# A gated attention and mixture-of-experts kernel: another order of work in its opening, in the last tiles of attention and in the first expert

**Trace summary.** One profiled execution on the slowest core, in us unless ns is written; L12 is line 12 of the kernel. 1 busy time (PEld: TensorE's weight loads), 2 busy tenths in 40 slices (PEclk: granted clock), 3 DMA queues, 4 the chain that ended last, 5 costly groups with the idle time before them and its releaser, 6 DMA issues.

```text
span 1870.4 us, 37004 instructions
## 1 busy us (share of the span) xinstructions
PE 1792.6 (96%) x12929; PEld 1310.5 (70%) x12993; DVE 1452.6 (78%) x2529; ACT 1230.9 (66%) x1795; POOL 1064.5 (57%) x817
## 2 busy tenths in 40 slices
PE   7999986499999999999999999999999999999997
PEld 3656655377777777777777777777777777777775
DVE  3989997677777777777777777777777777777772
ACT  4989984466666666666666666666666666666662
POOL 1000000766666666666666666666666666666651
PEclk9999996799999999999999999999999999999998
DMA  6577763499999999999999999999999999999992
GB/s 222 201 236 255 254 218 146 156 311 303 301 300 300 301 302 299 302 301 300 301 299 302 302 302 299 301 302 301 300 300 302 300 301 301 302 299 301 301 288 46
DMA packets 92232, 516.96 MB, mean 276 GB/s; under 512 B 17056, under 2 KB 19616, under 8 KB 67744
## 3 DMA queue, kind: packets, MB, share of 16 engines
q1 hardware_dynamic: 46304, 357.59, 48.7%
q0 software_dynamic: 43008, 151.04, 35.0%
q10 hardware_dynamic: 2880, 7.87, 1.5%
HBM read 409.21 MB, written 107.22 MB: 276 GB/s over the span
## 4 chain that ended last, share of the span: by engine, by line
PE 89%; DVE 5%; issue 2%; ACT 1%; POOL 1%; DMA 1%; SPq 0%; POOLq 0%; DVEq 0%; ACTq 0%
PE ps_gu L476 53%; PE ps_d L485 26%; PE ps_s L395 4%; PE ps_l L413 2%; PE ps_j L384 2%; PE ps_t L405 1%; POOL xg L1085 1%; DVE zb L750 1%; DVE xb L906 1%; DVE zb L778 1%; DMA xb<-in_x 0%; PE ps_w L428 0%; PE ps_t L384 0%; DVE at L812 0%; ACT hT L579 0%
## 5 line engine op out<-in xcount | busy, mean ns | idle before, releaser
L1085 POOL DMA_INDIRECT xg<-h_rows,g_idx x512 | 727.8, 1421 | 191.0 <-issue 137.1
L476 PE MATMUL ps_gu<-xT,split_g 128*128 128x256 bf16 x4608 | 536.9, 273 | 24.1 <-DVE xT L980 24.1
L476 PE MATMUL ps_gu<-xT,split_u 128*128 128x256 bf16 x4608 | 534.9, 273 | 0.0
L476 PEld LDWEIGHTS ps_gu<-xT,split_g 128*128 128x128 bf16 x4608 | 452.0, 98 | 91.0 <-issue 24.3
L485 PE MATMUL ps_d<-split_d,act 128*128 128x512 bf16 x2240 | 494.0, 379 | 5.5 <-DVE act L969 2.2
L476 PEld LDWEIGHTS ps_gu<-xT,split_u 128*128 128x128 bf16 x4608 | 451.2, 98 | 52.5
L485 PEld LDWEIGHTS ps_d<-split_d,act 128*128 128x128 bf16 x2304 | 225.3, 98 | 260.6 <-issue 2.3
L684 ACT ACTIVATE ob<-ps_d,wcol 128x512 f32<-128x512 f32 x256 | 171.3, 687 | 345.2 <-PE ps_d L485 345.2
L1105 POOL DMA_INDIRECT out<-ob,s_idx x128 | 205.2, 1603 | 299.6 <-ACT ob L684 217.6
L975 DVE STREAM_TRANSPOSE xt<-xg 128x512 f32<-128x512 f32 x256 | 166.5, 689 | 162.6 <-DMA xg<-h_rows,g_idx 162.6
L959 DVE TENSOR_TENSOR split_d<-raw_d,split_d 128x1536 bf16<-128x1536 f32 x128 | 219.3, 1755 | 74.1 <-ACT split_d L661 74.1
(11 more groups left out here) (96 smaller groups left out, 1372.4 us busy)
## 6 DMA issues: line engine op xcount, KB each, us to landing
raw_d<-in_wd SPq DMA_DIRECT2D x63, 1536.0 KB
raw_g<-in_wg SPq DMA_DIRECT2D x62, 1536.0 KB
raw_u<-in_wu SPq DMA_DIRECT2D x62, 1536.0 KB
h_rows<-hrow SPq DMA_DIRECT2D x34, 640.0 KB, 3.5
xb<-in_x SPq DMA_DIRECT2D x32, 512.0 KB, 4.5
out<-xb SPq DMA_DIRECT2D x32, 512.0 KB, 3.2
xg<-h_rows,g_idx POOLq DMA_INDIRECT x512
ctx_sb<-in_ctxT SPq DMA_DIRECT2D x4, 1024.0 KB, 6.2
```

Of the source, the lines that this page charges most:

```text
L476: mm = pe.matmul(ps_gu[m][:, t, :], w[:, wi, k, m * P:(m + 1) * P], xT[u][:, k, xi, :], start=(k == 0 and (wi, xi) == (0, 0)), stop=(k == ...
L1085: p.indirect_dma_start(out=xg[u][:, g, :], out_offset=None, in_=h_rows, in_offset=bass.IndirectOffsetOnAxis(ap=g_idx[u][:, g:g + 1].bitcas ...
```

**Starting point.**

| | us |
|---|---|
| median of 3 runs | 1872.34 (1871.48 to 1873.27) |
| the profiled execution, its time | 1872.16 |
| its span | 1870.4 |

**Computes.**

```python
x = x + tanh(g_xattn[0]) * xattn(ctx, ctx, mask, key_mask, layernorm(x), Wq, bq, Wk, bk)
x = x + tanh(g_ffn[0])   * moe(layernorm(x), gate_w, wg, wu, wd)
# xattn: qp = ctx Wq' + bq; kp = ctx Wk' + bk; s = (qp kp') / 16 * layernorm(x); masked; softmax(s)
# moe: 64 experts, top 8 of softmax(x gate_w'), weights normalised over the 8;
#      each expert takes its first 256 tokens in token order:
#      out = (silu(inp wg) * (inp wu)) wd, 1024 -> 384 -> 1024, added back by weight
```

**Modification.** It touches three places and leaves the loop over the experts as it is, but for the numbers in its waits.

Opening: PE runs 56 bf16 matmuls of 128 columns on a tile of ones ahead of the first projection, which waits for the key weight and half a context; the other small loads are issued by ACT, which also loads its function table with a small Exp on the ones. The chunks are ordered by half of the context; masks are loaded in two parts. Row sums and squares of tiles 0 to 2 are threaded between the copies on ACT, the masks between other steps on DVE. The first chunk of batch 1 moves into the loop, which projects chunk g in place of g+1.

Last tiles: the loops end at tile 30, and the rest is written out on each engine: turns of a tile ahead of places, groups of idle matmuls (12, 8, 8, 24) between, x1 and the bias of tile 31 ahead of routing steps of earlier tiles on DVE, and on ACT the products of tiles 29 and 30 (`place_tokens`) and the last three row shares (`row_shares`).

Hand-over: the table is made in fp32; four fp32 matmuls with a matrix `spread` (one operation on POOL in the opening) copy it to the partitions that need it, into a PSUM bank of its own, and one DVE operation makes the first expert's index, another the piece table. POOL gathers expert 0 from that index, each of the eight gathers with its own semaphore; DVE turns each 32 rows when they land, ACT and DVE split them (`first_high_part`, `first_low_part`) between the weights' parts. PE runs ten bf16 matmuls of 256 columns after each of turns 4 to 7. `first_expert` on DVE does both down parts, then expert 1's weights around the three activations, then expert 1's turns; ACT loads its Silu table ahead of the first weights.

```diff
-        CHUNKS = [(1, 0, 0), (1, 0, 1), (1, 1, 0), (1, 1, 1), (0, 0, 0), (0, 1, 0), (0, 0, 1), (0, 1, 1)]
+        CHUNKS = [(1, 0, 0), (1, 1, 0), (0, 0, 0), (0, 1, 0), (1, 0, 1), (1, 1, 1), (0, 0, 1), (0, 1, 1)]
...
-                sp.dma_start(ctx_sb[b % 2][:], ctxT[b]).then_inc(ctx_loaded[b % 2], 16)
+                for n in range(2):
+                    cols = slice(n * NH, (n + 1) * NH)
+                    sp.dma_start(ctx_sb[b % 2][:, :, cols], ctxT[b, :, :, cols]).then_inc(ctx_loaded[b % 2][n], 16)
...
-            sp.dma_start(w_qk[:, 1], wkT).then_inc(w_loaded, 16)
-            sp.dma_start(b_qk[:, 1], bkT).then_inc(w_loaded, 16)
+            def load_mask(js):
+                sp.dma_start(mask_u8[:, js], mask[js.start * P:js.stop * P].rearrange("(j p) s -> p j s", p=P)).then_inc(mask_loaded[js.start // 2], 16)
+
+            sp.dma_start(w_qk[:, 1], wkT).then_inc(wk_loaded, 16)
             load_ctx(0)
-            sp.dma_start(w_qk[:, 0], wqT).then_inc(w_loaded, 16)
-            sp.dma_start(b_qk[:, 0], bqT).then_inc(w_loaded, 16)
             load_x(0)
-            sp.dma_start(gates[:, 0:1], g_x.partition_broadcast(P)).then_inc(gates_loaded, 16)
-            sp.dma_start(gates[:, 1:2], g_f.partition_broadcast(P)).then_inc(gates_loaded, 16)
-            load_kpm(0)
-            sp.dma_start(mask_u8, mask.rearrange("(j p) s -> p j s", p=P)).then_inc(mask_loaded, 16)
+            load_mask(slice(0, 2))
             load_x(1)
+            load_mask(slice(2, TB))
...
-                pe.wait_ge(ctx_loaded[b % 2], 16 * (b // 2 + 1))
+                pe.wait_ge(ctx_loaded[b % 2][n], 16 * (b // 2 + 1))
...
-            pe.wait_ge(w_loaded, 16 * 4)
+            pe.wait_ge(consts_made, 1)
+            for _ in range(WARM):
+                pe.matmul(ps_w[:, 0], ones[:], ones[:], start=True, stop=True)
+            pe.wait_ge(wk_loaded, 16)
             for i in range(6):
+                if i == 2:
+                    pe.wait_ge(wq_loaded, 16)
                 project(0, i)
...
-            project(1, 0)
-            for g in range(N + 4):
-                if 2 <= g < N + 2:
+            for g in range(N - 1):
+                if g >= 2:
                     positions(g - 2)
                 if g >= 4:
                     places(g - 4)
-                if 1 <= g <= N:
+                if g >= 1:
                     turn_h(g - 1)
-                if g + 1 + TB < N:
-                    project((g + 1) // TB + 1, (g + 1) % TB)
-                if 1 <= g <= N:
+                if g + TB < N:
+                    project(g // TB + 1, g % TB)
+                if g >= 1:
                     logits(g - 1)
                 if g + 2 < N:
                     scores(g + 2)
-                if g == N + 1:
-                    counts()
+
+            def idle_turns(n):
+
+                for _ in range(n):
+                    pe.matmul(ps_j[:, 0:P], ones[:], ones[:], start=True, stop=True)
+
+            pe.wait_ge(proj_out, 8 * B)
+            positions(N - 3)
+            turn_h(N - 2)
+            places(N - 5)
+            idle_turns(12)
+            logits(N - 2)
+            turn_h(N - 1)
+            places(N - 4)
+            positions(N - 2)
+            idle_turns(8)
+            logits(N - 1)
+            places(N - 3)
+            positions(N - 1)
+            counts()
+            idle_turns(8)
+            places(N - 2)
+            idle_turns(24)
+            places(N - 1)
+            pe.wait_ge(spread_made, 1)
+            pe.wait_ge(pos_used, N)
+            pe.wait_ge(table_made, 1)
+            for a in range(QS):
+                mm = pe.matmul(ps_x[:, a].rearrange("p h e -> p (h e)"), spread[:, a], table_f[:].rearrange("p h e -> p (h e)"),
+                               start=True, stop=True)
+            mm.then_inc(spread_done, 1)
...
-                            pe.wait_ge(xT_out, 4 * e + k // 2 + 1)
+                            if first:
+                                pe.wait_ge(first_low, NG)
+                            else:
+                                pe.wait_ge(xT_out, 4 * e + k // 2 - 3)
+            marks = ident[:].bitcast(BF16)
+            for g in range(4, NG):
+                pe.wait_ge(first_turned, g)
+                for _ in range(10):
+                    pe.matmul(ps_d[3][:, 0:2 * P], marks[:, 0:P], marks, start=True, stop=True)
...
+            s.dma_start(b_qk[:, 1], bkT).then_inc(bias_loaded, 16)
+            s.dma_start(w_qk[:, 0], wqT).then_inc(wq_loaded, 16)
+            s.dma_start(b_qk[:, 0], bqT).then_inc(bias_loaded, 16)
+            s.dma_start(gates[:, 0:1], g_x.partition_broadcast(P)).then_inc(gates_loaded, 16)
+            s.dma_start(gates[:, 1:2], g_f.partition_broadcast(P)).then_inc(gates_loaded, 16)
+            s.dma_start(kpm_u8[:], kpm[0].partition_broadcast(P)).then_inc(kpm_loaded, 16)
+            s.wait_ge(consts_made, 1)
+            s.activation(junk[0][:, 0:P], ones[:], ACT.Exp).then_inc(table_ready, 1)
+            s.wait_ge(bias_loaded, 32)
...
-            for i in range(6):
-                project_out(0, i)
+            s.wait_ge(table_ready, 1)
+            project_out(0, 0)
+            project_out(0, 1)
+            x_sum(0)
+            project_out(0, 2)
             s.wait_ge(gates_loaded, 32)
             s.activation(tanh_g[:], gates[:], ACT.Tanh).then_inc(tanh_ready, 1)
-            for g in range(2):
-                x_sum(g)
+            project_out(0, 3)
             x_square(0)
+            project_out(0, 4)
+            x_sum(1)
+            project_out(0, 5)
             x_square(1)
+            x_sum(2)
             project_out(0, 6)
             softmax(0)
             project_out(0, 7)
-            project_out(1, 0)
...
+            def row_shares(g):
+
+                s.wait_ge(shares_ready, g - (N - 4))
+                s.wait_ge(routed, g)
+                s.activation(hrow[g % 4][:, :, QH:QW], ew[g % 2][:].unsqueeze(1).to_broadcast([P, QS, E]), ACT.Copy,
+                             scale=r8[:, g % 2, 1:2]).then_inc(routed, 1)
+
+            def place_tokens(g):
+
+                s.wait_ge(one_hot, g + 1)
+                s.wait_ge(hot, g)
+                s.activation(at[g % 2][:, 1], at[g % 2][:, 1], ACT.Copy, scale=token_no[:, g:g + 1]).then_inc(hot, 1)
+
+            x1_square(N - 1)
+            turned_out(N - 2)
+            normalize(N - 1)
+            expert_weights(N - 3)
+            row_shares(N - 3)
+            turned_out(N - 1)
+            expert_weights(N - 2)
+            place_tokens(N - 3)
+            row_shares(N - 2)
+            expert_weights(N - 1)
+            place_tokens(N - 2)
+            row_shares(N - 1)
...
+            def first_expert():
+
+                s.activation(ob[1][:, 0, 0:1], ident[:, 0:1], ACT.Silu).then_inc(silu_table, 1)
+                for part in range(2):
+                    gate_high(0, 0, part, True)
+                for part in range(2):
+                    up_high(0, 0, part, True)
+                for g in range(5):
+                    first_high_part(g)
+                down_high(0, 0, True)
+                first_high_part(5)
+                down_high(0, 1, True)
+                first_high_part(6)
+                first_high_part(7)
+                s.wait_ge(silu_table, 1)
+                weights(0, 0)
+                gate_high(1, 1, 0, True)
+                gate_high(1, 1, 1, True)
+                up_high(1, 1, 0, True)
+                silu(0, 0)
+                up_high(1, 1, 1, True)
+                silu(0, 1)
+                silu(0, 2)
+                for q in range(4):
+                    turned_high(1, 1, q)
+                weights(1, 1)
+                rows_out(0, 0, True)
+                if g >= N - 3:
+                    share.then_inc(shares_ready, 1)
+                    yield
+                    return
...
+            for q in range(QS):
+                v.memset(quarter_no[q * 32:(q + 1) * 32], float(q)).then_inc(quarters_made, 1)
             v.wait_ge(tanh_ready, 1)
             chain.link(v.tensor_scalar(shift[:], tanh_g[:, 0:1], -1.0 / H, None, ALU.mult))
             minus_mean(0)
+            key_mask(0)
+            mask(0)
+            mask(1)
+            x_variance(0).then_inc(var_ready, 1)
+            v.wait_ge(mask_used, 2)
+            both(0)
+            both(1)
             minus_mean(1)
-            x_variance(0).then_inc(var_ready, 1)
+            for j in range(2, TB):
+                mask(j)
             x_variance(1).then_inc(var_ready, 1)
+            v.wait_ge(mask_used, TB)
             v.wait_ge(consts_made, CONSTS)
             scaled_scores(0)
-            both(0)
-            both(1)
...
+            steps(added, N - 1, 3)
+            steps(routes, N - 5, 1)
+            steps(weighted, N - 5, 1)
+            steps(routes, N - 3, 1)
+            x1_variance(N - 1).then_inc(var_ready, 1)
+            steps(routes, N - 3, 5)
+            steps(weighted, N - 4, 3)
+            minus_mean1(N - 1)
```

(67 more changed lines are left out.)

192 lines of the change are left out of this document (112 added, 80 removed).

**Predicted.** PE taken as the bound; time winnable only where it waits or runs slowly: opening, last tiles, hand-over. 9.1 - 0.35 + 17.0 = 25.8 us off 1872.2 gave 1846.4; range 1840 to 1857.

**Outcome.** Faster: a run takes 1.6% less time than it did.

The changed kernel took 1845.2 us (median of four runs, 1842.44 to 1845.62) against 1872.8 of the kernel before on the same chip (1871.48 to 1877.62): a ratio of 0.9844, 95% interval 0.9829 to 0.986. The prediction was 1846.4.

The account below looks back on a forecast made before the run.

Parts of the forecast that it names:

- The opening: Start of the kernel: warm matmuls and reordered loads, sums and masks let PE turn tile 0 at 35.6, 9.1 us earlier.
- The hand-over: From routing table to experts: matmul-made index, earlier gathers, full-rate first expert; expert 1 starts 17.0 us earlier, last tiles included.
- the rival of the weight stream, F: Expert loops: weight loads at another phase against the gathers leave PE waiting in each expert; slower overall, chance 0.05.
- Rival B: Low clock holds through last tiles, spread and first expert, idle turns being too weak: 1850 to 1852 us, chance 0.15.
- The rule weighed there: Last tiles: if transposes do not count as busy for the clock gate, the kernel comes out 3.2 us later.
- The other rule: Expert 0's gathers beside a busy DVE: shared SBUF interfaces slow them, expert start 1.2 us later; none taken in the sum.
- the last tiles: End of attention: earlier x1 of tile 31 and faster logits make the table ready at 318.3, 7.4 us earlier.
- until 300.1 nothing differs: Attention loop up to the last tiles: no change expected on the old kernel's clock.
- minus 0.35 for the middle: Attention loop: one projection moved there from the opening fills 0.35 us more than the idle time it hides.
- rival C: Attention loop: the low-clock score tiles change in number; fewer would give 1838 to 1841 us, chance 0.08.
- the stall of expert 0: Expert 0, before its down matmuls: 2.24 us of PE idle, an activation queued behind expert 1's turns, would go.
- DVE and ACT, not the gathers: Before expert 0: DVE and ACT work on rows and weights ends last, at 337.4; the last gather lands at 334.2.

Follow-up runs that it names:

- experiment 1: Changed kernel without the 56 warm matmuls ahead of the first projection: 1848.87 us, ratio 0.9875 to the kernel before.
- experiment 2: Changed kernel without the four groups of idle matmuls (12, 8, 8, 24) in the last tiles: 1846.17 us, ratio 0.9854 to the kernel before.
- experiment 5: Changed kernel with expert 1's turns and splits again ahead of expert 0's activations 1 and 2 on DVE and ACT: 1851.56 us, ratio 0.9887.
- experiment 10: Changed kernel plus 18 unread matmuls ahead of the router's logits in the late tiles without a projection (passes 24 to 30): 1841.04 us, ratio 0.9826.
- Experiment 8: Changed kernel with 4 instead of 24 idle matmuls in front of the last place matrix: 1844.42 us, ratio 0.9842.
- Experiment 4: Changed kernel with tile 12's row load issued ahead of the third context load and a key mask: 1840.26 us, ratio 0.9819.
- experiment 3: Changed kernel without the forty matmuls PE runs after turns 4 to 7, ahead of expert 0: 1845.0 us, ratio 0.9844.
- experiment 9: Changed kernel with places again in front of the transposes of h in the last two tiles: 1845.71 us, ratio 0.985.
- experiment 11: Changed kernel with ACT's down input of group 1 issued behind the first expert's last first-layer part: 1843.19 us, ratio 0.9833.

**Why the prediction was right, and where it was not.**

**Right in size and mechanism.** The opening: 9.1 us predicted for tile 0, 8.82 measured. The warm matmuls lift the rate, and experiment 1 prices them at some 2 us. The hand-over from the table on: predicted 2.5 from the finished table to the first gather, measured 1.97 (the 2.26 above counts from the start of the table operation); 16.7 from there to expert 0, measured 16.59; 23.6 to expert 1, measured 23.48. The rest of the experts is unchanged, 1492.39 against 1492.32, so the rival of the weight stream, F, had no part. Rival B did not come: the clock rose in time for both logits, which had been slow (3.67 each). The rule weighed there, that transposes do not count as busy for the gate (the Trainium skill, TensorE: Matmul & The Clock Gate, Part 4: PE-mode transpose), stays open: in experiment 2 the clock rose with no idle matmuls, but logits stood beside the transposes. The other rule, of SBUF interfaces that GpSimd shares with a DVE reading two SBUF inputs (the Trainium skill, GPSIMD Engine Reference, Specifications), agrees in direction: the eight gathers beside a working DVE took 1.37 us on average, 1.02 to 1.03 the shortest. The kernel before shows the same side by side: its first three gathers, begun while DVE split weights (until 336.7), took 1.82, 1.08 and 1.35 us, the five behind them, with DVE idle, 1.01 each. And in experiment 5, where DVE stood idle from 332.1 to 341.8, the seven gathers begun in that time took 1.01 to 1.04, while the three that the changed kernel began from 332.2 to 337.5, beside DVE's splits, took 1.36 to 2.25.

**Right by errors that offset.** The first projection was forecast at 7.05 and began at 6.94, but not for the reason given. The sum had the context landed near 5.5 and the warm matmuls end last; they ended at 6.07, since 56 of them took 5.01 us and not 6.0, and the context landed near 6.9, some 1.4 us late. That both came out near 7 is luck; without warm matmuls (experiment 1) the start still waited for the context, until 7.29. Further, within the 8.82, the six projections were to run without a gap and scores(0) to start at 18.2; they started at 19.15, since the sum took x0 to be there and never costed its load (ACT idle 1.50, PE 0.66). From the scores to the turn it was then 16.77 instead of 17.4: the last five passes on ACT took 5.3 us and not 5.7, and PE ended its scores of tile 2 at the same time. (The 4.3 us given for masks 2 to 7 are those of seven masks; six took 3.69, and were no limit.) How often x0 is late is a matter of the run: in experiment 10, whose opening is the same, nothing waited for it, scores(0) started at 18.18 as forecast, and tile 0 was turned at 34.94.

**Mis-sized: the last tiles,** 7.4 predicted, 6.19 measured. Two terms. The 24 idle matmuls were costed at the high rate, with places(31) right behind the comparison; they ran at the low rate for 2.56 us, behind an idle of PE that the sum did not see, and places(31) began at 305.25 though their matrix was ready at 304.18: 1.1 us. Experiment 8 shows that four instead of 24 gain nothing, since the price is paid by what follows. And normalize(31) waited 1.24 us for a row store, which was not costed either; it ended just as PE was free, so this cost nothing.

**The step that failed: "until 300.1 nothing differs", with minus 0.35 for the middle.** The middle gained 4.39 us, not minus 0.35. Of it 2.8 are tile 12: its load wait is shorter (2.58 instead of 3.67 idle on ACT) and its score tile is not slow. The other 1.6 are one slow score tile fewer from 24 on (two instead of three). The prediction named the slow tiles as rival C, with chance 0.08, and took none of it in the sum; the wait for tile 12's rows it did not name. Experiment 4 shows where that wait comes from, experiment 10 what makes tiles from 24 on slow. Why both were smaller in this profile than in the one before is open: the wait was 2.15 to 3.49 us in the variants that keep it, and tile 12 was slow again in those of experiments 1, 3 and 9. By spans the gain was 29.7 us instead of 25.8; this term was 4.7 too low in the sum, and all the others together 0.8 too high. That the median came out 1.2 us from the forecast, while the profiled execution is 4.0 below, is thus partly luck of the tiles.

**The reason for the stall of expert 0 was right, its price was not.** The 2.24 us of the earlier trace rows went, as said. But the prediction costed only the stall that the kernel before showed. Experiment 5 puts the old order back under the new hand-over and it costs 9.4 us: now that expert 0 starts earlier against the gathers of expert 1, the rows are later than its activations, and behind a stall of 6.36 the down matmuls run slow. Without this part the change would have lost a quarter (by medians) to a third (by marks) of its gain; the sum had it at 2.24.

**Who ends last before expert 0:** "DVE and ACT, not the gathers" is not so; experiment 11 shows the last gather level with ACT's split within 0.3 us. The prediction had left the gathers' slowing beside DVE out of the sum, and the eight took 13.1 us, not 11.5; the 1.6 us more used up most of the slack that it gave them. So the start was right with the last gather on the edge, and not behind DVE's work.

**What to carry to other kernels.**

When a stage is made to start earlier, cost each order behind it against the new arrival of its data, not by the stall that the old trace shows: an engine's queue that waited 2 us can wait 10. Where an engine is nearly full, look at what its short idle gaps do to its clock; filling them with work that nobody reads was worth 3.05 us here, over seven tiles. And read parts from their own marks in the trace, since a total that scatters by 2 us hides effects of 2 us.

**What was not expected of the hardware.**

- A pause of 1.1 us in each tile of about 8.2 went with a granted clock of 0.95 over 64 us and score tiles of 5.35 instead of 3.65; with 18 matmuls of 128 columns in the pause the clock was 1.00.
- The last indirect gather of an expert's rows landed 2.0 us after the end of its issue in the kernel before, at a DMA share of 0.40, and 7.1 us after it in experiment 5, at a share of 1.03.
- The first projection, which waits for half a context, began anywhere from 6.88 to 8.16 us in kernels whose opening is the same.
